# A second, unread product of 256 columns per tile in the first pass, and root products on one bank

### Which function is being tuned?

```python
xn = layernorm(x)
neigh_sum = segment_sum(xn[dst], src)          # first pass over the edges
H = relu(xn @ W_root + neigh_sum / deg @ W_neigh + b)
gg = segment_sum(abs(H[src] - H[dst]) ** 2, src) / deg   # second pass
x = x + tanh(gg)
x = x + experts(layernorm(x))                  # router, top 2 of 6, three products each
```

### What does the change do?

Ahead of each tile's product in the first pass TensorE does one more product, with the same one-hot matrix as weights and a constant block of ones, broadcast to 256 columns, as the moving side. It is written to columns 256 to 511 of bank 7, which nobody reads, and has no semaphore of its own. The root products, which alternated between the banks 6 and 7, all go to bank 6, so each waits until ScalarE has copied the one before. `D` is 256, `W2` is 512, `KD` is 2.

```diff
@@ pe_pass @@
                 if k >= BANKS:
                     e.wait_ge(s_add[i], k - BANKS + 1)
+                if i == 0:
+                    e.matmul(ps[7][:, D:W2], hot[:, k % HOTS, :], ones[:, :].unsqueeze(1).to_broadcast([P, KD, P]),
+                             start=True, stop=True)
                 e.matmul(out_, hot[:, k % HOTS, :], moving, start=True, stop=True).then_inc(s_sum[i], 1)
@@ pe_root @@
-                if a >= 2:
-                    e.wait_ge(s_rA, a - 1)
+                if a:
+                    e.wait_ge(s_rA, a)
                 for j in range(KD):
-                    e.matmul(ps[6 + a % 2][:, 0:D], lhs[:, a % 2, j * P:(j + 1) * P], wg[:, j, :], start=(j == 0),
+                    e.matmul(ps[6][:, 0:D], lhs[:, a % 2, j * P:(j + 1) * P], wg[:, j, :], start=(j == 0),
                              stop=False)
-                e.matmul(ps[6 + a % 2][:, 0:D], ones[0:1, :], bg[:, :], start=False, stop=True).then_inc(s_rP, 1)
+                e.matmul(ps[6][:, 0:D], ones[0:1, :], bg[:, :], start=False, stop=True).then_inc(s_rP, 1)
@@ act_root @@
-                e.activation(node[:, a, :], ps[6 + a % 2][:, 0:D], ACT.Copy).then_inc(s_rA, 1)
+                e.activation(node[:, a, :], ps[6][:, 0:D], ACT.Copy).then_inc(s_rA, 1)
```

### Where does the old version spend its time?

The page is one execution under the profiler, slowest core; times in us unless marked ns, Lnnn a source line. Parts: engine busy times, 40 slices in busy tenths (PEclk is TensorE's granted clock), DMA queues, the critical chain, the costliest instruction groups (busy, mean ns, idle before and its releaser), DMA issues.

```text
span 3486.6 us, 37405 instructions
## 1 busy us (share of the span) xinstructions
PE 2383.4 (68%) x8562; PEld 1370.4 (39%) x8562; DVE 1984.1 (57%) x5179; ACT 913.4 (26%) x2562; POOL 2139.9 (61%) x2203
## 2 busy tenths in 40 slices
PE   6563465655566566668677777777777777798995
PEld 3452243333334343436222222222222222587884
DVE  8997344444444444445455666666666667566654
ACT  4695000000000000003222222222222223565552
POOL 4476666666666666666666666666666664124555
PEclk7555677776777777678788898888888888899998
DMA  0214333333333333332533333333333332334444
GB/s 26 75 4 104 92 94 90 95 91 92 94 91 94 91 92 94 91 94 74 156 92 90 93 91 94 91 93 91 92 92 93 91 94 83 120 109 139 137 134 128
DMA packets 172728, 329.43 MB, mean 94 GB/s; under 512 B 43611, under 2 KB 108833, under 8 KB 172519
## 3 DMA queue, kind: packets, MB, share of 16 engines
q0 software_dynamic: 103872, 259.13, 26.1%
q1 hardware_dynamic: 68647, 67.92, 6.0%
HBM read 284.40 MB, written 42.11 MB: 94 GB/s over the span
## 4 chain that ended last, share of the span: by engine, by line
PE 45%; DVE 16%; another core or an unknown queue 14%; issue 12%; POOL 5%; DVEq 4%; DMA 3%; ACT 1%; SPq 0%; POOLq 0%; ACTq 0%
PE ps L1082 33%; DVE big L1118 11%; PE ps L1905 6%; DVEq L1091 3%; PE ps L1879 2%; POOL edge_list L541 2%; DVE graph L1111 2%; DMA edge_list<-big 2%; POOL big L1188 1%; DVEq L1118 1%; PE ps L1137 1%; PE ps L1857 1%; DVE node L787 1%; PE ps L1928 1%
## 5 line engine op out<-in xcount | busy, mean ns | idle before, releaser
L1082 PE MATMUL ps<-arena,graph 128*128 128x258 f32 (+1 forms) x3512 | 1611.6, 604 | 840.8 <-DVE graph L1111 523.6
L1118 DVE TENSOR_TENSOR big<-ps,big 128x258 f32 (+1 forms) x1756 | 981.5, 559 | 913.2 <-remote 518.7
L1082 PEld LDWEIGHTS ps<-arena,graph 128*128 128x128 f32 x3512 | 740.2, 234 | 1705.9 <-issue 1625.5
L1047 POOL DMA_INDIRECT arena<-h_table,graph x878 | 842.2, 959 | 425.3 <-issue 222.5
L1047 POOL DMA_INDIRECT arena<-xn_table,graph x878 | 833.6, 949 | 434.2 <-issue 194.0
L1111 DVE TENSOR_SCALAR graph<-iota,graph 128x128 f32<-128x128 f32 x1756 | 530.9, 303 | 304.1 <-issue 176.2
L1063 ACT ACTIVATE arena<-arena 128x256 f32<-128x256 f32 x878 | 345.8, 413 | 916.5 <-PE ps L1082 475.9
L1146 ACT ACTIVATE late<-ps 128x256 f32<-128x256 f32 x49 | 18.8, 384 | 1121.9 <-remote 948.1
L1485 POOL DMA_INDIRECT arena<-xn_table,node x118 | 121.7, 1032 | 276.5 <-PE ps L1857 141.8
L594 PE MATMUL ps<-big,arena 128*128 128x128 f16 x832 | 97.7, 306 | 85.6 <-ACT big L631 85.6
L541 POOL DMA_INDIRECT edge_list<-big x64 | 112.5, 1758 | 68.2 <-issue 50.9
(11 more groups left out here) (293 smaller groups left out, 1833.3 us busy)
## 6 DMA issues: line engine op xcount, KB each, us to landing
y_table<-big SPq DMA_DIRECT2D x57, 256.0 KB
arena<-xn_table,graph POOLq DMA_INDIRECT x878
arena<-h_table,graph POOLq DMA_INDIRECT x878
xn_table<-node SPq DMA_DIRECT2D x7, 896.0 KB, 4.8
h_table<-node SPq DMA_DIRECT2D x7, 896.0 KB, 4.1
node<-in_x SPq DMA_DIRECT2D x1, 6144.0 KB
late<-h_table SPq DMA_DIRECT2D x12, 512.0 KB
big<-in_x SPq DMA_DIRECT2D x12, 512.0 KB
```

Source lines behind the costliest of these rows:

```text
L1047: e.indirect_dma_start(out=row, out_offset=None, in_=table, in_offset=bass.IndirectOffsetOnAxis(ap=idx[:, k:k + 1], axis=0)).then_inc(s_ro ...
L1082: e.matmul(out_, hot[:, k % HOTS, :], moving, start=True, stop=True).then_inc(s_sum[i], 1)
L1118: e.tensor_tensor(block, ps[a % BANKS][:, 0:width], block, ALU.add).then_inc(s_add[i], 1)
```

### How fast was the old version?

| what | value |
|---|---|
| median of three timed runs | 3488.88 us (3483.0 to 3489.27) |
| the profiled execution: time, span | 3488.34 us, 3486.6 us |
| TensorE (PE) busy | 2383.4 us, 68% |
| weight loads (PEld) busy | 1370.4 us, 39% |
| VectorE (DVE) busy | 1984.1 us, 57% |
| ScalarE (ACT) busy | 913.4 us, 26% |
| GpSimd (POOL) busy | 2139.9 us, 61% |
| L1082, products of both passes | x3512, 1611.6 us |
| L1047, gathers of the first and second pass | x878, 833.6 us; x878, 842.2 us |

### Did it help?

Slower: a run takes 0.61% more time than it did.

The changed kernel takes 3506.57 us (median of 9 runs, 3498.7 to 3517.63) against 3485.28 us before (10 runs, 3481.45 to 3489.97): a ratio of 1.0061, with a 95% interval of 1.0049 to 1.0073. It is slower by 0.6%, some 21 us. The profiled execution has a span of 3503.4 us, 16.8 us more than before.

The account below looks back on a forecast made before the run. The prediction took GpSimd's gathers, not TensorE, to bound the first pass. From 3488.9 us it added 6 us for working off the ring and took off 1 us for more clock: 3494 us, range 3478 to 3518 us.

Parts of the forecast that it names:

- The likeliest case: Whole kernel: 3494 us, 0.15% more than before; chance 0.48 of staying within 0.2%.
- The pass is set by the gathers: First pass: bound by GpSimd's gathers, one per 1.420 us, and not by TensorE; the change removes nothing.
- The second pass already runs what the change makes of the first: Second pass: 512 columns per tile at nearly the same pace, one gather per 1.431 us against 1.420 us.
- The 0.89 us read as TensorE's pitch there: Bursts of landed rows, second pass: TensorE sets 0.89 us per tile; VectorE sets the first pass's 0.62 us.
- A slower burst, near 0.89 us per tile, is off the path: First-pass bursts: 0.89 us per tile stays ahead of a gather's 1.25 us, so the added 0.27 us is hidden.
- The 6 us forecast for working off the ring at the end of the pass: End of first pass: up to 24 rows still to work off, 0.27 us more each, adding 6 us.
- The root products on one bank cost nothing: First pass: root products wait for a copy made some 17 tiles earlier, so one bank adds nothing.
- A busier TensorE is granted more clock, worth 1 to 3 us: Lone tiles and start of the stage between passes: more granted clock makes them 1 to 3 us quicker.
- The rival, slower through two products at half clock: First pass: 1.7 us per tile at half clock frees slots late; 3505 us, or 3520; slower by over 0.2%: 0.40.

### Why was the prediction right in its range and wrong on the cause?

The likeliest case was 3494 us, within 0.2% of before, in a range of 3478 to 3518 us, with a chance of 0.40 for slower. Measured were 3506.57 us, 0.6% slower. The time lay in the range, the likeliest case did not come true, and the 5 us that it forecast became 21. That the range held is luck in part: the term that made the loss was in no sum.

**The main cause.** The change puts two weight loads and two matrix instructions more per tile into TensorE's queue, as a second product, and these cost the time, not their columns. Per tile, root products included, the trace has 6.0 instructions of that queue before and 10.0 after. Read against what each variant took (times in us; "gathers" from the first gather of the first pass to the last; "gaps" the number and the total time of intervals of over 2.2 us from one sum of VectorE to the next; "rest" the other time from the first sum to the last):

```
instructions per tile   variant                                       gathers    kernel    gaps        rest
 6.0                    before                                        1250.5     3485.3    145, 604     659
 6.0                    root products on one bank alone               1252.0     3488.3    146, 585     678
 6.0                    one product of 512 columns                    1251.1     3488.9    143, 527     739
 8.0                    unread product in 16 bits, 256 columns        1258.7     3490.9    156, 576     692
10.0                    unread product of 256 columns behind the own  1267.2     3504.9    167, 574     707
10.0                    the change, unread product ahead              1271.1     3506.6    167, 545     741
10.0                    unread product of 2 columns ahead             1275.2     3520.5    152, 518     780
10.0                    no unread product, four wait instructions     1333.4     3558.5    158, 666     677
```

The number that shows it: with the same 512 columns per tile in one product instead of two, at a granted clock of 0.87 against the change's 0.89, the kernel took 3488.9 us instead of 3506.6. Between these two the rest is the same, 739 and 741 us, and the change has 24 gaps more and 18 us more in them, nearly all of what its gathers take longer. Against the kernel before, the columns of either lengthen the rest by some 80 us, as the bursts are slower, and the gaps shorten: a slower burst alone is taken up by the ring. Four instructions per tile that reach no array cost 72 us, so instructions of the queue can cost time by themselves. They don't cost alike, and with the 2 columns, at a clock of 0.69, the extra time lies in the rest and not in gaps. A price per instruction is therefore not shown; that the second product costs by its instructions and not by its columns is.

**The pass is set by the gathers: wrong.** This step of the prediction looked at GpSimd's pace, 1.42 us per gather, and took it for GpSimd's and the memory's own. A gather with the step to the next takes 1.25 us. The rows landed 2.4 us after issue and then lay 24 us in the ring, which was full; the missing 0.17 us per tile are waits for semaphores of TensorE's products. The page had a hint that was passed over: the chain of waits gave TensorE 45% of the span, L1082 alone 33%. The Trainium skill (Perfetto Trace Analysis, Optimization Strategy) asks to find, for each gap, the semaphore that is waited for and the instruction that updates it. Done here, the trace bears it out in part: over both passes of the kernel before, the gathers stood idle 197.6 us until a product of TensorE and 226.0 us until something that the profile couldn't name.

**The second pass already runs what the change makes of the first: wrong, and this was the argument that decided.** The prediction took the second pass, with its 512 columns per tile, for a model of the changed first pass. It has them as one product, with 6.1 instructions per tile in TensorE's queue, and the change has 10.0. In the prediction's sum the two loads and two matrix instructions more had no price at all; it priced the columns, 0.27 us each time. The comparison was by columns and busy time, and the kernel that the second pass is a model for is the one with a single product of 512 columns, whose gathers take 1251.1 us, as before. The 0.89 us read as TensorE's pitch there is VectorE's, whose 0.28 and 0.69 us stand without a pause; TensorE's weight loads at 2000.34 to 2001.63 us follow each other by 0.43 us, 0.86 us per tile.

**A slower burst, near 0.89 us per tile, is off the path: right.** The variant with one wide product has 0.86 us in its bursts, as the change has 0.87, and loses nothing. The 6 us forecast for working off the ring at the end of the pass did not show: from the last gather to the last sum 21.1 us went by, 19.3 before and 17.2 with the root products on one bank alone, and these differences are no larger than the spread.

**The root products on one bank cost nothing: right.** Alone they gave 3488.3 us, a ratio of 1.0007 (0.9993 to 1.002).

**A busier TensorE is granted more clock, worth 1 to 3 us: the clock came, the gain did not.** In the window from 900 to 1200 us it went from 0.75 to 0.89. The Trainium skill (TensorE: Matmul & The Clock Gate, What's actually happening) says that activity releases the throttle; the trace agrees where the columns are added, and shows that recorded busy time doesn't stand for it: with 2 columns instead of 256 the same window had 0.69, with 248 us busy against 240. What the clock is worth shows there: with the ring worked off at 0.50 instead of 0.99 the way to the second pass took 8.0 us more.

**The rival, slower through two products at half clock: its 3505 us were near, its mechanism was not.** It let slots come free late because a tile took 1.7 us at half clock. The change was granted 0.89 of the clock, and the wide product, with the same columns at 0.87, lost nothing. The direction was named for a wrong reason.

**What stays open.** The gaps come in slow stretches, in which wait instructions of TensorE's queue that are already met follow each other by 0.70 us or twice that, instead of 0.10 us. What sends the queue into them was not found. The traces narrow it down. In the first pass the gaps lie around the root products, which come every 17 tiles: before, behind the 30th tile, 461 of 562 us of gaps fall on the tiles from three ahead of a root product's tile to the one behind it, partly the root product's own time. After the change 212 of 505 us do, and 150 us fall ten to twelve tiles behind it, where before there were 39. Root products are not needed for it, though: the second pass has none, and its gaps, 446 us before, recur every 20 us. No run moved or removed the root products. The loading of the instructions themselves is a rival that the pages bear on:

```profile
q8 instruction: 81, 1.33, 0.2%
```

```profile
q8 instruction: 95, 1.56, 0.2%
```

These are the packets, the MB and the share of the transfers of one queue over the span, before and after: 14 blocks of 16 KB more, with 3512 instructions more. In the first pass a block came every 60 us before and every 37 us after, and a slow stretch (gaps that begin less than 7 us apart) every 22 and every 15 us. So one block per stretch isn't the trigger; that the blocks take part is not excluded, nor that the recording of the instructions does. Open too is why wait instructions cost over three times as much as loads and products of the same number. In the variant with the waits each also takes 0.10 us in a fast stretch, between the one-hot matrix and the product. That the slow stretches are the way by which the second product costs time is read from the gaps of one profile each and not tried by itself: no run took them away. The step from 6.0 over 8.0 to 10.0 instructions is that of one profile each, too.

### What carries over to other kernels?

When a ring of buffers is full, ask who empties it: compare landing with use before calling a loop bound by its transfers. Two stages are the same work for an engine only if they have the same number of instructions in its queue, not only the same columns or busy time, so in a kernel like this filler work, if any, belongs into wider instructions rather than into more of them. Waits that are already met are not free on TensorE either.

### What did the runs show of the hardware that was not expected?

- TensorE's queue has recurring stretches, one of 12 us in the rows shown, in which it moves in steps of 0.70 us, against 0.10 us outside them for wait instructions that are already met. In the second pass they recur every 20 us in all the profiles.
- In such stretches the sums of the kernel before came most often 4.2 us apart, and at the end the updates of four products came together: in the trace of the kernel before they are recorded 0.04 us apart, when the records of some of these products had ended over 5 us earlier. The recorded end of a matrix instruction is thus not the time at which its semaphore is seen.
- The clock that is granted can move a time against the work: 254 columns less per tile made the kernel 14 us slower than the change (3520.45 and 3506.57 us), 8 of them at the end of the first pass, where TensorE ran at 0.50.
